# Pairwise bilinear products of 24 fields: the second tile's output is stored in five pieces instead of two

## The edit

The second tile (s = 1, ahead of the loop) is stored in the five pieces in which the first and the last are stored. The semaphore counts follow: the odd buffer now has as many extra pieces as the even one when VectorE waits for it in the loop, and one set more at the end.

```diff
             def store(c, s, left):
                 tile = number(c, s)
                 for n, chunk in enumerate(CHUNKS):
-                    for k0, k1 in FINE[n] if s == 0 or left == 0 else [chunk]:
+                    for k0, k1 in FINE[n] if s < 2 or left == 0 else [chunk]:
                         sp.wait_ge(scaled, tile * UNITS + end_of(k1))
...
             for b in range(2):
                 for n in range(len(CHUNKS)):
-                    sp.wait_ge(stored[b][n], 16 * (TILES // 2 + len(FINE[n]) - 1))
+                    sp.wait_ge(stored[b][n], 16 * (TILES // 2 + (1 + b) * (len(FINE[n]) - 1)))
...
                     if u in chunk_start and s >= 2:
                         chunk = chunk_start.index(u)
-                        extra = len(FINE[chunk]) - 1 if s % 2 == 0 else 0
-                        dve.wait_ge(stored[s % 2][chunk], (c * 2 + s // 2 + extra) * 16)
+                        dve.wait_ge(stored[s % 2][chunk], (c * 2 + s // 2 + len(FINE[chunk]) - 1) * 16)
```

## What the kernel has to compute

```python
# x: (4096, 24, 64) f32, W: (276, 64, 64) f32
i_idx, j_idx = pairs of range(24), i < j
xi = x[:, i_idx, :]
xj = x[:, j_idx, :]
y = einsum('bpe,pef->bpf', xi, W) * xj      # (4096, 276, 64) f32
```

## The kernel as it stood

| what | value |
|---|---|
| time, median of 3 runs | 771.73 us (771.34 to 772.2) |
| the profiled execution: its time, its span | 772.3 us, 770.5 us |
| VectorE (DVE) busy | 668.0 us, 87% |
| TensorE (PE) busy | 650.6 us, 84% |
| DMA, mean over the span | 415 GB/s |
| DMA from 100 to 700 us | share 1.00, 428 GB/s |
| chain that ended last | DMA 54%, PE 17%, DVE 15%, issue 9% |
| idle of DVE until a store had landed | 54.6 us, 26 times |
| first store of the loop (tile 2, steps 0 to 2) made ready | 64.2 us |
| load of x for two tiles | 1536 KB |

### Profiler output for the unedited kernel

How to read it: one execution, slowest core, us unless ns; L and a number is a source line. 1 busy time by engine, 2 the same in 40 slices (tenths; PEclk the granted TensorE clock), 3 DMA queues, 4 the chain that set the end, 5 groups by cost and what they waited for, 6 DMA issues and landing times.

```text
span 770.5 us, 10608 instructions
## 1 busy us (share of the span) xinstructions
PE 650.6 (84%) x3392; PEld 364.7 (47%) x3392; DVE 668.0 (87%) x1120; ACT 52.4 (7%) x65; POOL 0.7 (0%) x6
## 2 busy tenths in 40 slices
PE   5999999998988888998889888889898898889920
PEld 3545555454654444644456544445444565444510
DVE  3999999999988888998889888889798898889930
ACT  1000000000000000000000000000000000000000
POOL 0000000000000000000000000000000000000000
PEclk9999999999999999899999999999899999999975
DMA  9979999999999999999999999999999999999991
GB/s 371 424 326 439 436 414 434 413 443 424 432 423 448 423 424 432 432 421 434 430 430 413 440 426 427 436 416 432 435 430 433 427 427 402 435 438 414 418 433 48
DMA packets 13115, 319.44 MB, mean 415 GB/s; under 512 B 1456, under 2 KB 1456, under 8 KB 1968
## 3 DMA queue, kind: packets, MB, share of 16 engines
q1 hardware_dynamic: 10656, 294.13, 89.5%
q10 hardware_dynamic: 2448, 25.17, 7.7%
HBM read 29.88 MB, written 289.41 MB: 414 GB/s over the span
## 4 chain that ended last, share of the span: by engine, by line
DMA 54%; PE 17%; DVE 15%; issue 9%; DVEq 1%; SPq 0%; ACT 0%
DMA out_dram<-out_sb 53%; DVE out_sb L280 12%; PE slot L209 8%; PE slot L213 7%; DVE out_sb L265 3%; PE slot L201 2%; DMA x_sb<-x_dram 1%; DVEq L261 1%; DVEq L268 0%; DVEq L135 0%; SPq L155 0%; ACT xt_sb L168 0%; DVEq L260 0%; DVEq L255 0%; DVEq L92 0%
## 5 line engine op out<-in xcount | busy, mean ns | idle before, releaser
L209 PE MATMUL slot<-w_sb,xt_sb 64*128 64x448 f32 (+6 forms) x1536 | 597.2, 522 | 79.5 <-DVE out_sb L280 72.2
L280 DVE TENSOR_TENSOR out_sb<-slot,x_sb 128x768 f32<-128x768 f32 (+6 forms) x736 | 639.6, 911 | 1.6 <-PE slot L213 1.5
L213 PE MATMUL slot<-w_sb,xt_sb 64*128 64x384 f32 (+6 forms) x1472 | 563.1, 514 | 0.0
L209 PEld LDWEIGHTS slot<-w_sb,xt_sb 64*128 64x128 f32 x1536 | 266.2, 191 | 272.9 <-DVE out_sb L280 256.5
L213 PEld LDWEIGHTS slot<-w_sb,xt_sb 64*128 64x128 f32 x1472 | 246.6, 191 | 39.8 <-issue 17.0
L265 DVE TENSOR_TENSOR out_sb<-slot,x_sb 128x64 f32<-128x64 f32 x384 | 80.0, 214 | 70.1 <-DMA out_dram<-out_sb 54.6
L168 ACT COPY xt_sb<-slot 128x768 f32<-128x768 f32 x64 | 51.1, 799 | 666.7 <-PE slot L201 666.7
L201 PEld LDWEIGHTS slot<-identity,x_sb 128*128 128x128 f32 x384 | 44.2, 149 | 60.3 <-DVE out_sb L280 45.9
L201 PE MATMUL slot<-identity,x_sb 128*128 128x128 f32 x384 | 59.7, 295 | 7.8 <-DMA x_sb<-x_dram 7.6
L168 ACT ACT_TABLE_LOAD x1 | 1.3, 1283 | 2.2 <-issue 2.2
L192 POOL TENSOR_SCALAR_AFFINE_SELECT identity<-identity 128x128 f32<-128x128 f32 x1 | 0.3, 293 | 0.2 <-POOL identity L190 0.2
## 6 DMA issues: line engine op xcount, KB each, us to landing
out_dram<-out_sb SPq DMA_DIRECT2D x30, 4896.0 KB, 34.8
out_dram<-out_sb SPq DMA_DIRECT2D x30, 3936.0 KB, 35.4
x_sb<-x_dram ACTq DMA_DIRECT2D x15, 1536.0 KB, 19.4
out_dram<-out_sb SPq DMA_DIRECT2D x2, 2912.0 KB, 20.1
out_dram<-out_sb SPq DMA_DIRECT2D x2, 1984.0 KB, 14.9
out_dram<-out_sb SPq DMA_DIRECT2D x2, 1440.0 KB, 12.9
out_dram<-out_sb SPq DMA_DIRECT2D x2, 1312.0 KB, 12.6
out_dram<-out_sb SPq DMA_DIRECT2D x2, 1184.0 KB, 20.2
```

The costliest lines, as they stand in the source:

```text
L209: nc.tensor.matmul(slots[slot][:, 0, 0:even * E], xt_sb[0:E, k, :], w_sb[0:E, q * E:(q + even) * E], start=True, stop=True).then_inc(even_ ...
L213: nc.tensor.matmul(slots[slot][:, 1, 0:jn * E], xt_sb[E:2 * E, k, :], w_sb[E:2 * E, q * E:(q + jn) * E], start=True, stop=True).then_inc(o ...
L280: done = nc.vector.tensor_tensor(both, products, xj.to_broadcast([P, 2, jn * E]), ALU.mult)
```

## Expected

The prediction took the DMA engines as the limit, with VectorE's output bounding them only in the first tiles. Holes of 4.0 us less 0.7 us returning gave 3.3 us off 771.73 us: 768.4 us, range 767.2 to 770.6 us.

## Measured

Change in run time: -0.42%.

Measured beside each other in six runs each, the kernel before took 771.97 us (771.25 to 772.82) and the changed kernel 768.97 us (768.88 to 769.22): 3.00 us less, a ratio of 0.9958 with a 95% interval of 0.9948 to 0.9968. The profiled execution of the changed kernel took 769.15 us, with a span of 767.4 us against 770.5 us.

The account below looks back on a forecast made before the run.

Parts of the forecast that it names:

- What bounds the kernel: From 100 us the DMA engines are full at 428 GB/s; VectorE's output bounds them only in the first tiles.
- What opens the holes: Tile 1's first pairs are ready near 37.6 us, but its stores are issued only at 43.47 and 55.18 us.
- Both holes close: The first four pieces, 6.06 MB or 14.2 us of transfer, last from near 42 us until the fifth can start, 56.2 us.
- The size of the holes, 4.0 us: DMA idle from 40 to 60 us: 3.65 us by shares, 4.2 us by bytes, entered in the sum as 4.0 us.
- The hole that returns behind tile 2, 0.7 us: Tile 2's first store ends at 76.4 us; its second, ready at 76 us, starts 1.1 us later: about 0.7 us idle.
- The sum: For the whole kernel, 4.0 - 0.7 = 3.3 us off 771.73 us, or 768.4 us.
- The way to a slower kernel: Smaller overlapping stores move at 400, not 428 GB/s, the hole moving behind tile 2: 1.5 us, 773.2 us; slower 0.02.

## Looking back

### Why the prediction was right

The main cause is shown: the change fills idle time of the DMA engines between 40 and 60 us, by issuing finished parts of the second tile earlier. With the five pieces kept but held back until the moments of the two old stores, the kernel took 772.77 us beside 772.33 us for the kernel before; issued as they become ready, 768.97 us beside 771.97 us. Point by point:

- **What bounds the kernel.** The prediction took the DMA engines as the limit, idle only in the first tiles. The traces agree: from 100 to 700 us the share is 1.00 at 428 GB/s in the kernel before and at 427 in the kernel after, and a lead of 1.20 MB at 100 us is still 1.18 MB at the end. The page "DMA: Bandwidth & Descriptors" of the Trainium skill, in its section on where 436 GB/s comes from, gives 435 GB/s as the ceiling of the ports between the DMA engines and SBUF; the 428 GB/s measured here over 600 us lie just under it, and by that ceiling little was to be had from faster transfers. The same section says that between HBM and SBUF a lower limit of about 358 GB/s binds; here the 428 GB/s were measured for just such transfers, and the measurement decides.
- **What opens the holes.** A store can't start before the last product that it holds, and the second tile's waited for three and nine steps of VectorE. Shown by holding the five pieces back until these steps were done: they were issued in two groups, at 42.79 and 54.48 us, and the DMA share from 50 to 55 us was 0.62 instead of 1.04. The same page of the Trainium skill says, in its section on the anatomy of a DMA (told there for a DMA issued by GpSimd), that the DMA engines don't wait on semaphores; the wait is the issuing sequencer's, ahead of the dispatch. By that rule a large store leaves the engines empty until its last step is done, and the trace agrees: in the kernel before no packet is under way from 53.84 to 55.59 us, and the second store is issued at 55.16 us. The view has, for that stretch (share 0.00):

```profile
53.00:55.00 2.00, 1.44 (x8) 0.77 (x10) 2.00 (x6) 0.00 (x0) 0.00 (x0) 1.00 0.00 0
```

- **Both holes close.** The prediction let the first four pieces (6.06 MB) run without a break from 42 to 56.2 us. They did run without a break: from 42 to 56 us the kernel after has a share of 1.02 at 427 GB/s, 5.98 MB, where the kernel before has 0.74 at 312 GB/s. They were about 1 us later than foreseen, from 42.89 us to the last packets of the fourth piece at 57 to 58 us. The two halves of the cut do not count alike. With only steps 0 to 2 cut the kernel took 772.24 us, as before: the hole near 43 us closed and the one behind it grew by about as much, since nothing new came until 54.93 us. With only steps 3 to 11 cut it took 770.06 us, 2.27 us less, which is the size of the hole near 54 us (2.3 us). The early pieces pay only when the later one follows them.
- **The size of the holes, 4.0 us.** Too large by 0.7 us as a gain. It lies about midway between 3.65 us (from the DMA shares) and 4.2 us (from the bytes). The changed kernel moved 8.18 MB from 40 to 60 us with shares of 0.96 to 1.04, not the 8.56 MB that the yardstick of 428 GB/s gives, so the bytes won are 8.18 - 6.77 = 1.41 MB, or 3.3 us. The missing part lies from 55 to 60 us, where a full share of 0.99 moved 365 GB/s. In the kernel before the same stretch had 328 GB/s at 0.87, which is 377 GB/s for a full share. The by-bytes sum had counted that slower stretch as idle time. Why it is slower is open: the load of x is issued at 56.05 us and has its first packet at 59.09 us, and in between the packets of the store take longer (1.41 us at the median from 58 to 59 us, 0.87 us from 60 us on, for 23296 bytes).
- **The hole that returns behind tile 2, 0.7 us.** This step missed: there is no such hole. The prediction let tile 2's first store end at 76.4 us and its second start 0.7 us later. The second was issued at 76.78 us and had its first packets at 77.90 us, but most of the first store's last packets ended only then, near 78 us, and the share counted over the packets' own durations is 1.00 or more in every quarter of a microsecond from 76 to 80 us. The view shows 0.80 from 77 to 79 us, and 0.71 from 79 to 81 us in the kernel before, only because it books packets where they start. The delay from issue to first packet, put at 1.1 us from the moment when the store is ready, was 0.8 us in the kernel before (43.47 to 44.3 us, and 55.16 to 55.98 us) and 1.1 us here, where the second store had to queue.
- **The sum.** 3.3 - 0 = 3.3 us in place of 4.0 - 0.7 = 3.3 us, and 3.00 us measured (2.5 to 4.0 us by the interval). The two terms were each 0.7 us too large and cancelled, so that the sum came out so near is in part luck. The errors are not unrelated: the bytes that did not move between 55 and 60 us were still queued at 76 us and kept the engines busy until the next store. That link is argued from the times above and not tested by a run.
- **The way to a slower kernel**, that small overlapping stores move at a rate of 400 GB/s and cost 1.5 us, is refuted: the changed kernel moved 427 GB/s from 42 to 56 us with the pieces overlapping, and with the five pieces held back the ratio was 1.0008 (0.9998 to 1.0017), which leaves at most 0.0017 x 772.3 = 1.3 us. A small price of the cut is in the packets: see the last section.

### What to carry to other kernels

When the DMA engines set the end, look for stretches in which they are idle, and count what they are worth in bytes against a stretch of the same mixture of loads and stores, not against the best rate. Cut a transfer where it lets work start before the queue runs empty, and go on cutting until the next large supply is due: closing one hole with bytes that the next hole then lacks gained nothing here (772.24 us against 772.33 us), while closing the last hole alone gained its full size (2.27 us for 2.3 us of idle). A cut that hands nothing over earlier gains nothing: five pieces issued at the moments of two took 772.77 us. And before you count a short stretch of low share as a hole, check whether packets that started earlier still run in it; a hole that was forecast at 77 us on whole transfers did not exist.

### What the runs showed of the hardware

Read off the views, a large store that is alone in the queues seems to move in a burst: from 44 to 48 us the kernel before shows 504 GB/s at a share of 1.18, then 378 GB/s at 0.88 from 48 to 52 us.

```profile
44.00:48.00 4.00, 3.82 (x22) 1.56 (x18) 4.00 (x7) 0.08 (x1) 0.00 (x0) 1.00 1.18 504
48.00:52.00 4.00, 3.75 (x23) 2.31 (x24) 4.00 (x10) 0.72 (x1) 0.00 (x0) 1.00 0.88 378
```

There is no burst. A packet of this store carries 31488 bytes and takes 1.17 us, all 16 engines start theirs nearly together, and a stretch that catches one start more or less is off by as much. Counted over the packets' own durations the share is 1.00 in every microsecond from 45 to 53 us, and the rate is 424 to 432 GB/s. So the rate of a stretch of a few us is no measure of what a store costs.

What a smaller packet costs can be read from their durations. In both kernels the median packet of 5376 bytes took 206 ns and that of 39168 bytes 1448 ns. That is 33792 bytes in 1242 ns, 27.2 GB/s for one engine and 435 GB/s for 16, and about 8 ns on top for each packet. The 435 GB/s agree with the ceiling that the Trainium skill gives in "DMA: Bandwidth & Descriptors", in the section on where 436 GB/s comes from; with the 8 ns, packets of 9472 bytes come to 426 GB/s and those of 39168 bytes to 433 GB/s. Each packet of a store holds what one partition has of it, so the five pieces make 640 packets of a tile instead of 256, 24 more for each engine: an estimate of 0.2 us for the cut, too little for these runs to show.
